# Turning the normalised rows of x for the projections: DMA transposes of fp16 parts in place of fp32 transposes on TensorE

**Profile.** One profiled execution on the slowest core, in us unless ns is written; L12 is line 12 of the kernel. 1 busy time (PEld: TensorE's weight loads), 2 busy tenths in 40 slices (PEclk: granted clock), 3 DMA queues, 4 the chain that ended last, 5 costly groups with the idle time before them and its releaser, 6 DMA issues.

```text
span 1082.2 us, 24152 instructions
## 1 busy us (share of the span) xinstructions
PE 1030.6 (95%) x9638; PEld 823.3 (76%) x9638; DVE 682.3 (63%) x1231; ACT 447.0 (41%) x689; POOL 324.3 (30%) x226
## 2 busy tenths in 40 slices
PE   5998999999999999999999999999999975999996
PEld 5765896788668866886788679766977754999995
DVE  6898547754675477557655764576457676666664
ACT  5553334433453344334333533443344462344442
POOL 0000055206420632163225322532230002455543
PEclk9998999999999999999999999999999985999998
DMA  9664726682777278628662766377545699745452
GB/s 351 229 108 85 139 98 132 130 166 79 134 147 149 79 146 138 145 79 160 134 135 94 159 132 124 103 149 137 117 140 109 108 290 356 197 76 76 75 75 31
DMA packets 302156, 149.13 MB, mean 138 GB/s; under 512 B 271232, under 2 KB 290934, under 8 KB 300896
## 3 DMA queue, kind: packets, MB, share of 16 engines
q1 hardware_dynamic: 291872, 123.20, 51.6%
q0 software_dynamic: 10176, 24.39, 9.2%
HBM read 56.96 MB, written 23.61 MB: 74 GB/s over the span
## 4 chain that ended last, share of the span: by engine, by line
PE 86%; DVE 7%; DMA 4%; issue 2%; ACT 1%; POOLq 0%; POOL 0%; SPq 0%; DVEq 0%; ACTq 0%
PE ps L1096 58%; PE ps L1182 18%; PE ps L1186 9%; DMA arena<-arena 2%; DVE arena L760 1%; DVE arena L770 1%; ACT arena L574 1%; DVE arena L783 1%; DVE arena L806 1%; DMA arena<-yn_rows_dram,arena 1%; DVE arena L821 1%; DVE arena L804 0%; PE ps L1104 0%; DMA arena<-in_x_dram 0%; DMA out_dram<-arena 0%
## 5 line engine op out<-in xcount | busy, mean ns | idle before, releaser
L1096 PE MATMUL ps<-arena 128*128 128x169 f16 (+7 forms) x6570 | 710.3, 269 | 11.1 <-issue 3.1
L1096 PEld LDWEIGHTS ps<-arena 128*128 128x128 f16 (+1 forms) x6570 | 529.5, 99 | 176.4 <-issue 8.7
L1182 PE MATMUL ps<-arena 128*128 128x256 f16 (+1 forms) x1936 | 225.9, 273 | 0.4 <-DMA arena<-arena 0.4
L592 ACT ACTIVATE arena<-arena,shift 128x1354 f32<-128x1354 f32 x88 | 125.4, 1425 | 234.2 <-DVE arena L783 204.5
L1182 PEld LDWEIGHTS ps<-arena 128*128 128x128 f16 (+1 forms) x1936 | 189.0, 98 | 26.0 <-issue 0.7
L770 DVE CUSTOM_DVE_ANT_0 arena<-ps,arena 128x1354 f32<-128x1354 f32 x88 | 137.7, 1565 | 92.5 <-PE ps L1096 58.5
L783 DVE TENSOR_TENSOR arena<-arena 128x1354 f16<-128x1354 f32 x88 | 153.1, 1740 | 54.8 <-DMA arena<-arena 28.6
L492 POOL TENSOR_TENSOR arena<-arena,wscale 128x1024 f32<-128x1024 f32 x32 | 63.4, 1980 | 412.2 <-DMA arena<-in_L_ffn_W_dram 330.0
L574 ACT ACTIVATE arena<-ps 128x676 f16<-128x676 f32 (+5 forms) x139 | 102.7, 744 | 199.1 <-PE ps L1096 198.0
L821 DVE SCALAR_TENSOR_TENSOR arena<-ps,arena 128x678 f16<-128x678 f32 (+3 forms) x120 | 108.6, 915 | 108.1 <-ACT arena L574 108.0
L574 ACT ACTIVATE arena<-arena 128x1354 f16<-128x1354 f32 (+4 forms) x120 | 138.8, 1163 | 74.9 <-DMA arena<-arena 68.1
(11 more groups left out here) (134 smaller groups left out, 318.6 us busy)
## 6 DMA issues: line engine op xcount, KB each, us to landing
arena<-in_L_ffn_W_dram SPq DMA_DIRECT2D x32, 512.0 KB, 4.5
w_split_dram<-arena POOLq DMA_DIRECT2D x32, 512.0 KB, 5.1
arena<-w_split_dram SPq DMA_DIRECT2D x8, 2048.0 KB, 11.4
arena<-in_adj_dram SPq DMA_DIRECT2D x1, 4062.0 KB, 17.2
arena<-arena SPq DMA_TRANSPOSE x203, 3.7
arena<-in_L_gnn_Wk_dram SPq DMA_DIRECT2D x4, 512.0 KB, 6.4
arena<-in_L_gnn_Wq_dram SPq DMA_DIRECT2D x4, 512.0 KB, 8.9
arena<-in_L_gnn_Wv_dram SPq DMA_DIRECT2D x4, 512.0 KB, 12.0
```

Source lines behind the costliest of these rows:

```text
L592: A.activation(prob[:, 0:N], logits, ACT.Exp, bias=shift[:], scale=1.0 / HALF, accum_out=col(sums, t)).then_inc(s["exp_done"], 1)
L1096: last = M.matmul(dst, lhs(a), rhs(b), start=start and n == 0, stop=stop and n == 2)
L1182: last = M.matmul(out_ps, probT[0:k, i % 2, 0, c * P:(c + 1) * P], vo[0:k, b, c, :], start=c == 0 and b == 0, stop=False)
```

**Starting point.**

- median of 3 runs: 1083.86 us (1082.01 to 1084.38)
- the profiled execution's own time: 1084.11 us
- its span: 1082.2 us
- PE (matmul) busy: 1030.6 us, 95%
- DVE (VectorE) busy: 682.3 us, 63%
- ACT (ScalarE) busy: 447.0 us, 41%
- POOL (GpSimd) busy: 324.3 us, 30%
- chain that ended last, PE's share: 86%
- DMA transposes: 203, 3.7 us from issue to landing

**Task.**

```python
def gnn(x, adj, Wq, Wk, Wv, Wout):          # x is already layer-normalised
    q = (x @ Wq).reshape(h, n, d)           # n = 1354, d = 256, h = 8
    k = (x @ Wk).reshape(h, n, d)
    v = (x @ Wv).reshape(h, n, d)
    a = einsum('hnd,hmd->hnm', q, k) * d ** -0.5 + adj + adj
    a = where(adj == 0, -1e6, a)
    a = where(adj == 0, 0.0, softmax(a))
    return einsum('hnm,hmd->hnd', a, v).transpose(1, 0, 2).reshape(n, h * d) @ Wout
x = x + gnn(layernorm(x), adj, ...)
x = x + ffn(layernorm(x), ...)              # top 2 of 8 experts, 256 -> 1024 -> 256
```

**Change tried.** For heads 1 to 7 the normalised rows are split into fp16 parts while still rows, in the space of the `Wout` load, and two DMA transposes (of 128 and of 48 rows) write `xnT`. Head 0 is turned on TensorE as before. Rows 43 to 48 of the second tile, and what stands beside them, are set to zero once, ahead of the load. `wout` also waits for the transposes, since it shares their source. Three semaphores are merged into others.

```diff
-        wo_in = m.take(DT * D, F32).rearrange("p (f n) -> p f n", f=DT)
+        wo_or_xs = m.take(2 * DT * D, F16)
+        xsp = wo_or_xs.rearrange("p (t s d) -> p t s d", t=2, s=2)
+        wo_in = wo_or_xs.bitcast(F32).rearrange("p (f n) -> p f n", f=DT)
...
             def rows_in(h):                       # SyncE
-                if h > 0:
-                    sp.wait_ge(s["xT_done"], h)
+                if h == 1:
+                    sp.wait_ge(s["xT_done"], 1)
+                elif h > 1:
+                    sp.wait_ge(s["xs_lo"], h - 1)
                 r0 = N // 8 * h
                 for t, k in HROWS:
+                    if h == 0 and t == 1:
+                        sp.wait_ge(s["xmean_set"], 2)
                     sp.dma_start(xh[0:k, t, :], x[r0 + t * P:r0 + t * P + k, :]).then_inc(s["x_loaded"], 16)
...
+            def rows_turn(h):
+
+                sp.wait_ge(s["xs_lo"], h)
+                for t, k in XS_ROWS:              # ((0, 128), (1, 48))
+                    sp.dma_start_transpose(xnT[:, :, :, t * P:t * P + k].rearrange("p s f n -> p (s f) n"),
+                                           xsp[0:k, t, :, :].rearrange("p s d -> p (s d)")).then_inc(s["xs_turned"], 16)
...
             def wout(h):
                 sp.wait_ge(s["wo_free"], h + 1)
+                if h > 0:
+                    sp.wait_ge(s["xs_turned"], 32 * h)
...
                 for t in range(T):
                     turn(h, t)
+                    if t == 7:
+                        rows_turn(h + 1)
...
             def rows_hi(h):                       # ScalarE, at t == 6
+                if h > 0:
+                    act.wait_ge(s["xn_ready"], 2 * h + 2)
+                    act.wait_ge(s["wo_free"], h + 1)
+                    for t, k in XS_ROWS:
+                        last = copy(xsp[0:k, t, 0, :], xh[0:k, t, :], S_X)
+                    last.then_inc(s["xT_hi"], 1)
+                    return
...
             def rows_lo(h):                       # VectorE
                 dve.wait_ge(s["xT_hi"], h + 1)
+                if h > 0:
+                    for t, k in XS_ROWS:
+                        last = V.scalar_tensor_tensor(xsp[0:k, t, 1, :], xh[0:k, t, :], S_X, xsp[0:k, t, 0, :], ALU.mult, ALU.subtract)
+                    last.then_inc(s["xs_lo"], 1)
+                    return
...
+            V.memset(xh[32:64, 1, :], 0.0).then_inc(s["xmean_set"], 1)
             V.memset(xmeanvar[:], 1.0).then_inc(s["xmean_set"], 1)
...
-                    if t == 6 and not last:
+                    if t == 7 and not last:
                         rows_lo(h + 1)
...
             def project(h, k, first=False):       # TensorE
-                if k == 0:
-                    pe.wait_ge(s["xT_lo"], h + 1)
+                if k == 0 and first:
+                    pe.wait_ge(s["xT_lo"], 1)
+                elif k == 0:
+                    pe.wait_ge(s["xs_turned"], 32 * h)
...
             def scores(h, t):
                     pe.wait_ge(s["logits_done"], T * h + t - 1)
-                    if t == 8 and h < H - 1:
-                        pe.wait_ge(s["xT_lo"], h + 2)
...
                     if t >= LAG:
                         attend(h, t - LAG)
-                    if t == 6 and h < H - 1:
-                        pe.wait_ge(s["logits_done"], T * h + 7)
-                        rows_turned(h + 1)
```

More of the change, by code:

```diff
@@ L47 @@
 XW = 176
+XS_ROWS = ((0, P), (1, XW - P))
 CH = [(0, 512), (512, 512), (1024, N - 1024)]
@@ L242, in build @@
         names = """consts_ready x_tail_zero xp_loaded x_loaded b1_loaded stats_done meanvar_done xmean_set half_set xvar_done guess_done square_done part_done half_done rstd_done
-            xn_ready xT_done xT_hi xT_lo b1_done b1_ready w_hi w_lo
+            xn_ready xT_done xT_hi xT_lo xs_lo xs_turned b1_done b1_ready w_hi w_lo
             tail_zero masks_made masks_ready pads_ready prob_pad
@@ L249, in build @@
             gate_in wg_hi wg_lo gate_done glog_ready top8_ready idx_ready idxf_ready gap_ready expgap_ready den_ready gate1_ready
-            gate2_ready gate_ready onehot_ready chosen_ready rank_done countsi_ready padi_ready padf_ready ends_ready
-            base_e_ready slot_e_ready pick_ready slotf_ready sloti_ready rowi_ready rowf_ready blockf_ready
+            gate_ready onehot_ready chosen_ready rank_done countsi_ready padi_ready padf_ready ends_ready
+            base_e_ready slot_e_ready pick_ready slotf_ready sloti_ready rowf_ready blockf_ready
             row_hot_ready block_hot_ready block_id_ready token_done spare_ready token_ready
@@ L747, in rows_lo @@
                 dve.wait_ge(s["xT_hi"], h + 1)
+                if h > 0:
[3 more added lines that the diff above has]
+                    return
                 V.scalar_tensor_tensor(xnT[:, 1, :, 0:HR], xT_ps, S_X, xnT[:, 0, :, 0:HR], ALU.mult, ALU.subtract).then_inc(s["xT_lo"], 1)
+            V.memset(xh[32:64, 1, :], 0.0).then_inc(s["xmean_set"], 1)
             V.memset(xmeanvar[:], 1.0).then_inc(s["xmean_set"], 1)
             V.memset(acc[:, T - 1, :], 0.0).then_inc(s["x_tail_zero"], 1)
-            dve.wait_ge(s["xmean_set"], 1)
+            dve.wait_ge(s["xmean_set"], 2)
             rows_var(0)
@@ L960, in _ @@
             dve.wait_ge(s["sloti_ready"], 1)
-            V.tensor_scalar(rowi, sloti, P - 1, None, ALU.bitwise_and).then_inc(s["rowi_ready"], 1)
-            dve.wait_ge(s["rowi_ready"], 1)
+            V.tensor_scalar(rowi, sloti, P - 1, None, ALU.bitwise_and).then_inc(s["sloti_ready"], 1)
+            dve.wait_ge(s["sloti_ready"], 2)
             V.tensor_copy(rowf, rowi).then_inc(s["rowf_ready"], 1)
@@ L1002, in _ @@
             dve.wait_ge(s["gate1_ready"], 1)
-            V.tensor_tensor(gate[:, 1, :], expgap, gate[:, 0, :], ALU.mult).then_inc(s["gate2_ready"], 1)
-            dve.wait_ge(s["gate2_ready"], 1)
+            V.tensor_tensor(gate[:, 1, :], expgap, gate[:, 0, :], ALU.mult).then_inc(s["gate1_ready"], 1)
+            dve.wait_ge(s["gate1_ready"], 2)
             V.tensor_tensor(gate, gate, rowok[:, :, 0].unsqueeze(1).to_broadcast([P, 2, T]), ALU.mult).then_inc(s["gate_ready"], 1)
```

**Estimate beforehand.** The prediction took PE to bound the kernel where the change acts. It summed 1083.9 - 3.4 (heads 1 to 6) - 6.2 (head 0) + 0.6 (added costs) = 1074.9 us and predicted 1075.0 us, 1072.0 to 1080.0 eight times in ten.

**After the run.** Change in run time: -0.52%.

| | before | after |
|---|---|---|
| median, us | 1083.86 (1082.01 to 1084.38) | 1076.78 (1075.7 to 1078.7) |
| ratio | | 0.9948, 95% interval 0.9933 to 0.9963 |
| the profiled execution's own time, us | 1084.11 | 1078.7 |
| its span, us | 1082.2 | 1076.7 |
| PE busy, us | 1030.6 | 1024.9 |

The medians differ by 7.1 us. The ratio of 0.9948 is 5.6 us of 1083.86, and its interval 4.0 to 7.3 us, so the gain is clear of zero while its size is known to some 2 us; the two profiled executions differ by 5.4 us. One execution of the kernel before, taken beside the last two experiments, was slow (1362.79 us at a mean granted clock of 0.748), and no figure here counts it. In the fences SPq is SyncE issuing a DMA.

A forecast was written before the change was run, and what follows sets the result against it.

The forecast's parts named there:

- PE's gain in head 0: Head 0, without the turn: PE gains 3.38 us idle, 1.06 us of transposes and 2.45 us of slow matmuls, 6.9 us.
- What VectorE's lag would leave of it: Head 0: VectorE, still making masks to tile 8, caps PE's 6.9 us at 6.2 and pays about 0.4 us itself.
- 0.56 us a head in heads 1 to 6, 3.4 us: Between two attention passes, removing four fp32 transposes from PE's line gives back 0.56 us a head, 3.4 us in all.
- None of it should reach PE outside head 0: The added DMA transposes, ScalarE copies and VectorE operations should not delay PE in any head but head 0.
- the route to slower that the prediction named: Small transposes at 5 us each delay tile 8's turn in every head; PE waits 14 us, 1089 us; slower 0.05.
- The start: Kernel start: a row load and the weight loads wait for two memsets, costing perhaps 0.2 us.

The follow-up runs named there:

- the last two experiments: Changed kernel without its 14 DMA transposes, 1078.08 us; changed kernel with the load of x issued behind tile 9's turn instead of tile 8's, 1075.07 us.

**Why the prediction held, and which of its terms were off.**

**The main cause.** Most of the gain is one wait in head 0, the first of the eight attention passes. There VectorE still makes masks and lags, and the turn of head 1's rows on TensorE needed a PSUM bank that VectorE had yet to read: PE idled 3.38 us, turned for 1.06 us, and ran the next 18 matmuls in 6.05 us instead of 3.60 at a mean granted clock of 0.58. The traces show head 0's stage 5.2 us shorter (113.81 to 108.62 us). Putting only head 1's turn back on TensorE cost 4.0 us in the median (1080.75 against 1076.78 us) and brought the stage back to 113.58 us. Adding only the wait, with nothing turned, cost 4.1 us (1080.89 us) and made the stage 112.29 us. So about 3.7 us of the stage hang on the wait and the low clock behind it, and 1.3 us on the transposes in that place, both net of a stall of 1.6 us at the start of head 1 that only the changed kernel has.

**PE's gain in head 0: right.** The forecast was 6.9 us for the idle time, the transposes and the slow matmuls together. The scores of tile 8, the first behind all three, start 7.5 us earlier (100.42 to 92.93), of which 0.5 us was there ahead of head 0's stage. The idle time alone lowered the clock: with the wait put back and nothing turned, the 18 matmuls took 5.29 us at a mean granted clock of 0.72. The Trainium skill, TensorE: Matmul & The Clock Gate, "What's actually happening", calls the throttled state the default and activity what releases it. The traces agree.

**What VectorE's lag would leave of it: a wrong step and a near number.** I took 6.2 us of the 6.9, since VectorE's masks would hold PE back, less 0.4 us of new work on VectorE: 5.8 us. 5.2 us came, but PE lost 1.6 us at the start of head 1, and not to masks. The turn of tile 9's probabilities took 6.9 us from issue to ScalarE's start, with the load of x issued 1.6 us ahead of it; before the change the load was 3.9 us ahead and the turn took 5.4 us. With that load moved behind the turn, it took 5.3 us, the stall was gone and the stage took 106.83 us: the whole 7.0 us. So the limit by VectorE that I had worked out was not there, and the one that was there I had not seen; that the two are of like size is luck.

**0.56 us a head in heads 1 to 6, 3.4 us: the mechanism right, 2.6 us came.** Transposes put back in PE's line without any wait took 0.57 us a head and 3.2 us over these heads. Head by head the gain is uneven: 0.3 us in head 1, 1.05 in head 2, 0.57 in each of heads 3, 5 and 6, and a loss of 0.4 in head 4, whose stage has a new stall of 0.8 us at the start of head 5. That stall was absent without the DMA transposes, but also with them where only the wait in head 0 was added, and 0.3 us with the load of x moved; its cause stays open.

**"None of it should reach PE outside head 0", of the DMA transposes: right but for that stall, and for a wrong reason.** I called them smaller than those of the probabilities (eleven blocks of 128 columns, 1.4 us). They have 4 blocks, and SyncE still spent a median of 1.64 us on each, 1.24 at least: the size did not make the issue short. Left out altogether, they gave back nothing of the 1.6 us at the start of head 1. The pair fits because SyncE has time to spare: ahead of its turns it still waited 129.0 us for PE (161.5 us before the change). Doubled, they held it for 5.36 us in one place and cost 7.8 us (1084.55 us), more than the whole gain. That is the route to slower that the prediction named, a delay of tile 8's turn; it stands one pair of transposes away.

**The start: 0.2 us of cost was forecast, none is seen.** The memset ended at 1.19 us, and head 0's first row maximum came 0.5 us earlier. In the eight traces of this case it came between 41.98 and 45.35 us, the two latest from one chip, so no 0.2 us can be read there.

**Behind the attention: a term that the forecast did not have.** Up to the last row maximum the changed kernel's trace is 8.3 us ahead, against a forecast of 8.9. From there to the last block's output it takes 3.5 us more (208.57 to 212.08), in code that the change alters only by two waits on merged semaphores. 1.7 us of it is one wait of PE for a DMA at 927.57 us, which the trace of before does not have. The six experiments run the same code there and take 209.26 to 211.62 us; the shortest, with only transposes added on TensorE, is 0.7 us above before and has no such wait. So at least 2.8 us between the traces of one and the same code is scatter, and the traced execution (1078.7 us) is the slowest of five with a median of 1076.78. Whether a part of the 3.5 us is a cost of the change stays open, as there is one trace of the kernel before and no run isolated it; so does how much of the 1.8 us between forecast and median it explains.

**What to carry to other kernels.**

An operation that costs 0.6 us where its engine is busy anyway can cost 7 us in the one pass where it waits for a late neighbour, so price each of its places from the trace, not the mean of the group. When work moves to a DMA queue, count how long the issuing engine is held and what stands behind it in order; and once PE's gap is closed, follow the next chain back to its queue, where moving one load was worth another 1.8 us of head 0.

**What the runs showed of the hardware.**

- A DMA transpose of 4 blocks of 128 columns kept SyncE 1.24 to 2.18 us, median 1.64 us, and landed 3.2 us after issue in the median (2.3 to 5.3). The eleven-block ones kept it 1.26 to 3.20 us, with medians of 1.38 us (high parts) and 1.56 us (low parts), and landed 3.6 and 3.8 us after issue in the median (3.5 to 8.5). About a third of the blocks saved nothing on the issue and some 1.2 us on the fastest landing.
- The two VectorE splits of rows (128 and 48 rows) took 0.42 and 0.41 us in head 0, where GpSimd was idle. In heads 1 to 6 GpSimd was at work on fp32 tensors, and they took 1.21 to 1.57 us and 2.10 to 2.11 us; each of these twelve ended 0.28 us behind the end of the GpSimd instruction that ran when it began. In the kernel with doubled transposes one later pair fell ahead of GpSimd's work and took 0.41 us each again. The Trainium skill, GPSIMD Engine Reference, "Specifications", says that GpSimd shares its SBUF interfaces with VectorE, with contention for VectorE instructions that have two SBUF inputs. These are such, and the traces agree. No stall of PE follows these splits in the changed kernel's trace.
